# A four-level transformer kernel: self attention by pairs of batches in two halves, and other PSUM banks in the last cross attention

### Which function is being tuned?

```python
# third expert layer (level 2), its first part
h = _rmsnorm(x, attn_norm_w)
qkv = h @ qkv_w + qkv_b                     # 16 query heads, 4 key and value heads of 64
q = _apply_rope(q, sin, cos)
k = _apply_rope(k, sin, cos)
logits = jnp.einsum('bhqd,bhkd->bhqk', q, k) / math.sqrt(DH)
logits = jnp.where(mask, -jnp.inf, logits)  # causal
lse = jax.nn.logsumexp(logits, axis=-1, keepdims=True)
denom_log = jnp.logaddexp(lse, attn_sink.reshape(1, H, 1, 1))
attn = jnp.exp(logits - denom_log)
y = jnp.einsum('bhqk,bhkd->bhqd', attn, v)
x = x + (y @ proj_w + proj_b)
...
# last cross attention (level 3)
kp = jax.nn.relu(jnp.einsum('bsd,de->bse', k, Wk) + bias_k)
vp = jax.nn.relu(jnp.einsum('bsd,de->bse', v, Wv) + bias_v)
scores = jax.nn.relu(jnp.einsum('bqe,bke->bqk', qp, kp))
logits = scores / jnp.sqrt(dk) + mask
out = jax.nn.relu(jnp.einsum('bqk,bke->bqe', logits, vp))
```

### What was edited?

The queries are kept in rows of 64 per batch, and each half of 16 batches is projected, attended and added before the next. The attention takes two batches at a time: batch t of a pair has its scores in partitions 64t to 64t+55. The queries become the stationary matrix (64 columns of it) and the keys, laid out with zeros where the other head's features are, the moving one (112 columns). The mask is added by a bf16 product into the same bank. The softmax works on 128 partitions by 448 elements, two such fronts for each pair. The tiles' zeros are written by GpSimd in the normalisation ahead. The values are projected twice, once for each half of the partitions. In the last cross attention three banks serve the projections and one the turned rows.

```diff
+            @block.gpsimd
+            def _(pool):
+                if clear is not None:
+                    clear(pool)
...
+        self.Q = ph.sb("Q", [P, QC, B // 2, 64])
+        self.KD = ph.sb("KD", [P, KVH, N // 2])
+        self.VS = ph.sb("VS", [P, B // 2, KVH, 2, DH])
+        self.MK = ph.sb("MK", [P, 2, 2, KVH, 2, S])
+        self.SM = ph.sb("SM", [P, 2, QH, 64])
...
+                        for n in range(B // 4):
+                            dve.wait_ge(v_full, n + 1)
+                            for h in range(2):
+                                rows = slice(h * H, h * H + S)
+                                nc.vector.tensor_tensor(VS[rows, 2 * n:2 * n + 2, :, h, :], vps[n % 2][rows, :, :].rearrange("p b (k d) -> p b k d", d=DH),
...
+                            for h in range(2):
+                                rows = slice(h * H, (h + 1) * H)
+                                keys = KD[rows, :, 2 * j * S:(2 * j + 2) * S].rearrange("p k (b s) -> p b k s", s=S)
+                                nc.gpsimd.tensor_copy(MK[rows, j % 2, :, :, h, :], keys).then_inc(s["keys_staged"], 1)
...
+                        def scores(j, f):
+                            if f == 0:
+                                pe.wait_ge(s["keys_staged"], 2 * (j + 1))
+                            if j >= 1:
+                                pe.wait_ge(s["centred"], 2 * (j - 1) + f + 1)
+                            bank = SC[f]
+                            nc.tensor.matmul(bank[:, 0:FW], identb[:, :], maskb[:, :, :].rearrange("p h s -> p (h s)"), start=True, stop=False,
+                                             skip_group_check=True)
+                            for c in range(4 * f, 4 * f + 4):
+                                at = (c - 4 * f) * 2 * S
+                                for t in range(2):
+                                    last = nc.tensor.matmul(bank[t * H:(t + 1) * H, at:at + 2 * S], Q[:, c, 2 * j + t, :],
+                                                            MK[:, j % 2, t, c // 2, :, :].rearrange("p x s -> p (x s)"), start=False, stop=True,
+                                                            tile_position=(0, t * H), skip_group_check=True)
...
+                        def values(j):
+                            for t in range(2):
...
+                                    last = nc.tensor.matmul(OB[t][:, kv * 2 * S:(kv + 1) * 2 * S].rearrange("p (c q) -> p c q", q=S),
+                                                            VS[:, 2 * j + t, kv, :, :].rearrange("p x d -> p (x d)"),
+                                                            PT[:, 2 * kv:2 * kv + 2, t * H:t * H + S], start=True, stop=True)
...
+                            turn(j, 0)
+                            turn(j, 1)
+                            if j + 2 < PAIRS:
+                                scores(j + 2, 0)
+                                scores(j + 2, 1)
+                            values(j)
...
+                        def centre(j, f):
...
+                            V.tensor_reduce(high, scores, AX.X, ALU.max).then_inc(s["topped"], 1)
...
+                            V.tensor_tensor(high, high, sink[:, heads_of(f)], ALU.max).then_inc(s["sunk"], 1)
...
+                            V.tensor_tensor(SM[:, k, heads_of(f), 0:S], scores, wide(top, k, f), ALU.subtract).then_inc(s["centred"], 1)
+                            V.tensor_tensor(es[:, k, heads_of(f)], sink[:, heads_of(f)], high, ALU.subtract).then_inc(s["sink_sub"], 1)
...
+                        def invert(j, f):
...
+                            V.tensor_reduce(sums, SM[:, k, heads_of(f), 0:S], AX.X, ALU.add).then_inc(s["summed"], 1)
...
+                            V.tensor_tensor(sums, sums, es[:, k, heads_of(f)], ALU.add).then_inc(s["added"], 1)
...
+                            V.reciprocal(sums, sums).then_inc(s["inverted"], 1)
...
+        for half in range(2):
+            project(half)
+            attend(half)
+            add_out(half)
...
-        kv = [ph.ps(f"kv{i}", [P, BANK]) for i in range(2)]
+        kv = [ph.ps(f"kv{i}", [P, BANK]) for i in range(3)]
         score = ph.ps("score", [P, NCH, BANK])
-        turn = [ph.ps(f"turn{i}", [P, BANK]) for i in range(2)]
+        turn = ph.ps("turn", [P, BANK])
...
                     turn_rows(j, 0)
+                    if more:
+                        keys(j + 1, 3)
                     turn_rows(j, 1)
                     if more:
-                        keys(j + 1, 3)
+                        keys(j + 1, 4)
                     turn_rows(j, 2)
                     if more:
-                        keys(j + 1, 4)
                         keys(j + 1, 5)
```

More of the change, by code:

```diff
@@ L192, in _, with normalise @@
                 sp.wait_ge(stored, 16 * len(groups))
-def normalise(nc, g, name, src, dst, centre=True, pre=None, again=False, keep=None, gain=None, shift=None):
+def normalise(nc, g, name, src, dst, centre=True, pre=None, again=False, keep=None, gain=None, shift=None, clear=None):
     NT = N // P
@@ L2264, in attention_layout @@
     for name, width in (("w", (QH * DH // P + KVH) * P), ("wv", KVH * DH), ("proj", QH * DH), ("swap", P), ("cos", S), ("sin", S),
-                        ("b", QH * DH // P + KVH), ("bv", KVH * DH), ("sink", QH * DH // P), ("proj_b", 1)):
+                        ("b", QH * DH // P + KVH), ("bv", KVH * DH), ("sink", QH), ("proj_b", 1)):
         out[name] = (at, width)
@@ L2268, in attention_layout, with __init__, clear, self_attention @@
     return out, at
-def self_attention(nc, g, h0, pack, pack_loaded):
-    QC, KC = QH * DH // P, KVH
+class AttentionTiles:
+    def __init__(self, ph):
+        QC = QH * DH // P
+        self.Q = ph.sb("Q", [P, QC, B // 2, 64])
[3 more added lines that the diff above has]
+        self.SM = ph.sb("SM", [P, 2, QH, 64])
+    def clear(self, nc, pool, cleared):
+        nc.gpsimd.memset(self.VS[:, :, :, :, :], 0.0).then_inc(cleared, 1)
+        nc.gpsimd.memset(self.MK[:, :, :, :, :, :], 0.0).then_inc(cleared, 1)
+        nc.gpsimd.memset(self.SM[:, :, :, S:64], 0.0).then_inc(cleared, 1)
+        nc.gpsimd.memset(self.Q[:, :, :, S:64], 0.0).then_inc(cleared, 1)
+        pool.wait_ge(cleared, 4)
+def self_attention(nc, g, h0, pack, pack_loaded, tiles):
+    QC, KC, H = QH * DH // P, KVH, 64
     C = QC + KC
     NQ, NK = QH * DH, KVH * DH
+    FW = QH // 2 * S
+    PAIRS = B // 4
+    HB = NBLK // 2
+    scale = 1.0 / float(np.sqrt(np.float32(DH)))
     layout = attention_layout()[0]
+    Q, KD, VS, MK, SM = tiles.Q, tiles.KD, tiles.VS, tiles.MK, tiles.SM
     def part(name, rows=P):
@@ L2287, in chunks @@
         return t.rearrange("p (c f) -> p c f", f=P)
+    proj, proj_b = chunks(part("proj")), part("proj_b")
+    w, wv, bv, b, cos, sin, swap = chunks(part("w")), part("wv"), part("bv"), part("b"), part("cos"), part("sin"), part("swap")
     with Phase(nc, "sa") as ph:
[L2290 to L2386, removed]
@@ L2388, in self_attention, with members @@
-        with Phase(nc, "saa") as pa:
-            few_keys_attention(nc, g, pa, S, causal, 1.0 / float(np.sqrt(np.float32(DH))), stage, stage_v, score, values, finish, False, sink=sink)
-        project_out(nc, g, "sao", [(proj[:, c, :], Q[:, c, :]) for c in range(QC)], proj_b[:, 0:1], None, h0)
+        ws, bs = ph.sb("ws", [P, C, P]), ph.sb("bs", [P, C])
+        maskb, identb = ph.sb("maskb", [P, QH // 2, S], BF16), ph.sb("identb", [P, P], BF16)
+        sink = ph.sb("sink", [P, QH])
+        def members(t):
+            return t[:, :, :].rearrange("p c (f two) -> p c f two", two=2)
@@ new lines, in project, with _ @@
+        def project(half):
+            with Phase(nc, f"sap{half}") as pp:
+                t1, t2 = pp.sb("t1", [P, 2, TB]), pp.sb("t2", [P, 2, TB])
+                plain = [pp.ps(f"plain{i}", [P, BANK]) for i in range(2)]
+                swapped = [pp.ps(f"swapped{i}", [P, BANK]) for i in range(2)]
+                vps = [pp.ps(f"v{i}", [P, 2, NK]) for i in range(2)]
+                w_swapped, b_full, full, turned, summed, v_full, v_out = (
+                    pp.sem(n) for n in ("w_swapped", "b_full", "full", "turned", "summed", "v_full", "v_out"))
+                with nc.Block() as block:
+                    @block.tensor
+                    def _(pe):
+                        if half == 0:
+                            pe.wait_ge(pack_loaded, 16)
+                            nc.tensor.matmul(swapped[0][:, 0:C], swap, b, start=True, stop=True).then_inc(b_full, 1)
+                            pe.wait_ge(w_swapped, 3)
+                        for n in range(C * HB):
+                            c, blk = n // HB, half * HB + n % HB
+                            x = g.HT[:, blk * TB:(blk + 1) * TB]
+                            if n >= 2:
+                                pe.wait_ge(turned, 2 * n - 2)
+                            nc.tensor.matmul(plain[n % 2][:, 0:TB], w[:, c, :], x, start=True, stop=True).then_inc(full, 1)
```

(118 more changed lines are left out.)

109 lines of the change are left out of this document (added).

### What does the profiler show before the change?

How to read it: one execution, slowest core, us unless ns; L and a number is a source line. 1 busy time by engine, 2 the same in 40 slices (tenths; PEclk the granted TensorE clock), 3 DMA queues, 4 the chain that set the end, 5 groups by cost and what they waited for, 6 DMA issues and landing times. The chain is left out here.

```text
span 2150.9 us, 31357 instructions
## 1 busy us (share of the span) xinstructions
PE 1986.0 (92%) x11698; PEld 1498.1 (70%) x11698; DVE 1127.9 (52%) x1945; ACT 747.8 (35%) x1521; POOL 939.7 (44%) x903
## 2 busy tenths in 40 slices
PE   5997998899789999889998999899998999999898
PEld 3676775888567777644548997577776666667676
DVE  2453332799348888667786553333333333333433
ACT  1443332688334444244003333133332322222232
POOL 0000661677116777332465442055654344443364
PEclk9998998999679999999996555899999999999899
DMA  7882211000100211000000000044442322211210
GB/s 309 331 337 91 76 32 41 1 0 0 32 36 32 64 45 52 18 2 1 33 0 1 0 0 0 20 173 146 141 139 94 123 86 87 87 58 60 87 52 18
DMA packets 49959, 156.17 MB, mean 73 GB/s; under 512 B 4423, under 2 KB 27060, under 8 KB 49188
## 3 DMA queue, kind: packets, MB, share of 16 engines
q1 hardware_dynamic: 49828, 154.43, 19.7%
HBM read 153.10 MB, written 1.32 MB: 72 GB/s over the span
## 5 line engine op out<-in xcount | busy, mean ns | idle before, releaser
L1962 POOL TENSOR_TENSOR f_sg<-f_sg,f_gate 128x448 f32<-128x448 f32 x256 | 300.7, 1175 | 385.0 <-ACT f_sg L1950 198.4
L1979 DVE TENSOR_TENSOR f_h<-f_sg,f_U 128x448 f32<-128x448 f32 x256 | 158.9, 621 | 325.4 <-POOL f_sg L1962 325.4
L1950 ACT ACTIVATE f_sg<-f_G 128x448 f32<-128x448 f32 x256 | 139.7, 546 | 341.7 <-PE f_G L1891 341.7
L2514 POOL TENSOR_SCALAR x_v<-x_v 125x512 f32<-125x512 f32 x96 | 139.8, 1484 | 144.0 <-DVE x_v L2661 144.0
L1889 PE MATMUL f_G<-f_xh,f_wh 128*128 128x448 f32 x256 | 181.2, 708 | 18.5 <-DVE f_xl L1973 18.5
L2106 ACT ACTIVATE f_sg<-f_zc,f1w_vec 128x448 f32<-128x448 f32 x128 | 85.7, 670 | 141.0 <-DVE f_zc L2121 140.5
L2661 DVE TENSOR_TENSOR x_v<-x_kv,x_bvb 125x512 f32<-125x512 f32 x96 | 66.4, 692 | 125.3 <-PE x_kv L2551 125.3
L2630 ACT ACTIVATE x_kT<-x_kv,pack 128x500 f32<-128x500 f32 x96 | 65.0, 677 | 162.1 <-PE x_kv L2540 160.4
L2073 PE MATMUL f_Y<-f_h,f1w_raw 128*128 128x448 f32 x256 | 117.3, 541 | 0.1
L1925 PE MATMUL f_Y<-f_h,f2h_raw 128*128 128x448 f32 x256 | 116.7, 538 | 0.4 <-DVE f_h L1979 0.4
L2121 DVE TENSOR_SCALAR f_zc<-f_G,f_low,f_high 128x448 f32<-128x448 f32 x128 | 94.6, 739 | 37.5 <-PE f_G L2028 35.8
(11 more groups left out here) (447 smaller groups left out, 4639.7 us busy)
## 6 DMA issues: line engine op xcount, KB each, us to landing
f_gate<-gates SPq DMA_DIRECT2D x56, 896.0 KB, 5.1
x_ctxT<-in_ctxT_dram SPq DMA_DIRECT2D x32, 1500.0 KB, 10.7
x_ctx<-in_ctx_rows_dram SPq DMA_DIRECT2D x16, 1536.0 KB, 10.4
f1w_raw<-in_L_ffn_W_dram SPq DMA_DIRECT2D x16, 256.0 KB, 3.0
f2h_raw<-in_L_ffn_W_up_dram SPq DMA_DIRECT2D x64, 64.0 KB, 1.9
f0w_raw<-in_L_ffn_W_dram SPq DMA_DIRECT2D x24, 128.0 KB, 2.2
f3w_WT<-in_f_weights_dram SPq DMA_DIRECT2D x2, 1536.0 KB, 8.1
x1f_cT<-in_cT_x1f_dram SPq DMA_DIRECT2D x1, 2048.0 KB, 7.8
```

Source lines behind the costliest of these rows:

```text
L1950: nc.scalar.activation(sg[:, n % SB, :], G[n % 2][:, 0:TB], ACT.Silu).then_inc(s["silu_done"], 1)
L1962: nc.gpsimd.tensor_tensor(part, part, gate[:, e % GB, block(b)], ALU.mult).then_inc(s["gated"], 1)
L1979: nc.vector.tensor_tensor(h[:, n % HB, :], sg[:, n % SB, :], UP[n % 2][:, 0:TB], ALU.mult).then_inc(s["h_ready"], 1)
L2514: nc.gpsimd.tensor_scalar(vm, vm, 0.0, None, ALU.max).then_inc(s["vals_ready"], 1)
```

### What were the times without the change?

| | |
|---|---|
| median of three runs | 2153.05 us (2147.88 to 2153.94) |
| profiled execution | 2152.76 us, its span 2150.9 us |
| TensorE matmul busy | 1986.0 us, 92% of the span |
| TensorE weight loads busy | 1498.1 us, 70% |
| VectorE / ScalarE / GpSimd busy | 1127.9 / 747.8 / 939.7 us |
| granted TensorE clock, mean | 0.91 of full speed |

### Did it help?

Faster: a run takes 4.2% less time than it did.

| | before | after |
|---|---|---|
| median | 2153.49 us (2147.88 to 2155.0) | 2063.44 us (2062.53 to 2066.11) |
| span of the profiled execution | 2150.9 us | 2064.3 us |
| mean granted clock | 0.91 | 0.949 |
| VectorE busy | 1127.9 us | 1106.0 us |
| GpSimd busy | 939.7 us | 902.3 us |

The kernel takes 0.9578 of the time before (95% interval 0.9559 to 0.9597), some 90 us less.

What follows compares the result with a forecast made beforehand. It expected halved softmax fronts at full clock to set the pairs' pace, with half-clock TensorE as the risk. Minus 67, plus 10, plus 8, minus 6, minus 4 gave minus 59, or 2094 us; it put 2100, range 2076 to 2142.

Steps and rivals of the forecast that it cites:

- The old layout at full clock is paced by VectorE: Old self attention stage: at full clock a batch takes 4.50 us, with VectorE busy 4.63 of 5 us.
- The clock would stay at full in the new layout: New self attention: full clock taken as likelier; otherwise half clock, pairs at 12 us and near 2170 us in all.
- A pair takes 6.5 to 7 us, for which 7 was put in the sum: New self attention: two softmax fronts of 3.3 us make a pair 6.5 to 7 us instead of 12.5.
- The old stage lasts some 197 us: Old self attention stage: some 197 us, to become two halves of 130 us together, minus 67.
- Filling and draining take 9 us a half: New self attention: each half of eight pairs at 7 us has 9 us more for filling and draining.
- The values twice cost 10 us, three more stage ends 8, and the output projection gives 6 back: Self attention: 16 more VectorE value passes plus 10, three stage ends with barriers plus 8, output projection off half clock minus 6.
- A third bank in the last attention gives 4 us: Last cross attention: a third bank wins the key blocks' wait, the single turning bank gives part back, minus 4 us.
- TensorE's own work for a pair: New self attention: TensorE's products for a pair of batches put at 5 us at full clock.

### Why the direction was right and the size wrong

The forecast was 2100 us, at least 2076, against 2153 before; the kernel went from 2153.49 to 2063.44 us. The cause is the self attention's middle stage, which fell from 205.6 to 110.8 us. Two causes of nearly equal size make that up. First, TensorE's clock: in the old stage it fell to half, 1.2 GHz, after some 30 us, and a batch took 6.25 us instead of 4.5. With nothing but an idle product of 448 columns, its result thrown away, added to each batch of the old kernel, the clock stayed at full and the kernel took 2106.86 us; the stage took 159.7 us. That is 46 of the 95 us. Second, the work itself: at full clock two batches took 9.06 us in that old layout and take 5.55 us in the new one, and the stage went from 159.7 to 110.8 us, the other 49. The clock's share is what it is worth in the old layout; the new layout at half clock was not run.

For the attention stage the forecast had 130 us in place of 197, 67 less, where the traces have 95 less. The 28 us between are three steps judged below: the pair (23 us), the length of the old stage (9 us), and the filling and draining, which took 4 us back. Another 6 us is what the forecast put on top of its own sum of 2094 us.

**The old layout at full clock is paced by VectorE.** Held, with the stall named below counted as its busy time. With the idle product halved to 224 columns VectorE stayed busy 38.1 of 40 us and a batch at 4.53 us in the traced execution.

**The clock would stay at full in the new layout.** It did, but by more luck than the forecast allows. It took another pair-wise attention, at 1.00 with TensorE busy 18.96 of 20 us, for a like mix of products. In that one the score products stream 448 columns and weight loads are busy 9.55 of 20 us; in the new stage they stream 112 and weight loads are busy 16.04 of 20 us, a share nearer to the old stage's just before its clock fell (3.76 of 5 us). The new stage shows 1.00 in one steady stretch and 0.91 in another. The runs do not show which property of the new stream of products holds it; they show that more TensorE work for each step did in the old one, and that half as much seems to have done so in one execution of five (2096.6 to 2116.9 us).

**A pair takes 6.5 to 7 us, for which 7 was put in the sum.** This step failed, and it is the largest error: a pair takes 5.55 us, so 16 pairs cost 23 us less than forecast. The estimate of 3.3 us a front (half a pair) had the three long passes right at 0.6 us each; it was the other 1.4 us, for four short operations and waits, that was too much, as the trace leaves some 0.9 us for them. The forecast never asked what made the short operations and waits of the old kernel long. In the old kernel the small maximum with the sink, 8 columns with two operands in SBUF, took 1.50 us, because GpSimd's query staging of 1.72 us ran beside it; alone, in the new layout, it takes 0.17 us. With the clock held by the idle product, 26 of the old stage's 32 took 1.2 to 1.5 us; in the old kernel as it was, mostly at half clock, only four did, so this stall counts in the second cause and not in the first. The change removes that multiply, since the keys, laid out with zeros by plain copies, take over the task of separating the heads. What remains is a wait on the two divisions, 0.42 and 0.33 us a pair. By these rows about 2.1 us of the 3.5 us saved for each pair at full clock are stall and some 1.4 us fewer passes: (1.33 + 0.12) x 2 - 0.75 = 2.15, with 0.12 us for a second small operation, 0.28 instead of 0.16. The stall was shown by adding it back: with one unused multiply of that size on GpSimd a pair, where the old layout had two, the same operation took 1.73 us, a pair 7.05 us and the kernel 2081.92 us. The split between stall and passes is worked out from the rows and was not run by itself.

On this the Trainium skill (SBUF — State Buffer, section "SBUF: two separate sides") says that VectorE and GpSimd share a pair of ports under an exclusive lock, held for a whole instruction, and that a VectorE operation with two SBUF inputs needs it against a GpSimd operation that reads SBUF. The traces agree: in the kernels before and after, every one of these small operations that took longer than its least time ended within 0.02 us of a GpSimd instruction, and the new subtraction, which reads one operand from PSUM, took 0.62 or 0.63 us in all 32 cases, also beside GpSimd's key copies.

**The old stage lasts some 197 us.** This missed as well: it lasts 205.6 us from its first staging to the output projection, 8.6 us more. The forecast does not say between which points it counted, so how it came to be short stays open.

**Filling and draining take 9 us a half.** Nearly: the halves take 55.6 and 55.2 us, eight pairs of 5.55 us make 44.4, which leaves 11. The clock reads 0.63 and 0.69 in the first ten of them, and 0.57 from 1136 to 1140 us, while the first half drains.

**The values twice cost 10 us, three more stage ends 8, and the output projection gives 6 back.** Right in sum, not in its parts: the forecast has +12 us and the traces +9.8. The projection grew by 10.5 us with its own further stage end in it, and the output projection gained 0.7 us, its two stages together. With the idle product the old output projection went only from 28.8 to 26.4 us: the clock had been at half only in its first 5 us (0.52 from 1337 to 1342 us, then 1.00), so 6 us were not there to gain.

**A third bank in the last attention gives 4 us.** Wrong, with little weight in the result. The wait was real and shrank (2.98 to 2.78 us for three key blocks), but with one bank for turned rows each group has to wait for the copy of the one before, and a pair takes 18.12 us instead of 18.08. The last attention took 291.0 us in each of four traces with two banks, and 292.1 to 293.7 us in four with three: it cost 1 to 3 us. With this part put back alone the kernel took 2067.87 us, no less than the 2063.44 us of the whole change, but in its trace 4.5 us of delay stood already at the start of the self attention.

**What paces the new pair.** VectorE first, TensorE next. Another 0.6 us of VectorE work for each pair made it 0.30 us longer, since half of it fell into the wait for the division; another 0.75 us of TensorE work made it 0.38 us longer and left TensorE without a gap. So TensorE's own work for a pair is some 5.2 us (5.93 - 0.75), near the 5 us that the forecast gave it. These are times of a steady pair; over the whole stages the two additions cost only 1.4 and 1.1 us. That relief of one engine alone would give little more is argued from this and was not run.

### What carries over to other kernels?

Before costing a new layout from the durations of the old, look for short operations with long times: an operation of 8 columns at 1.50 us is not work but a stall, and the instruction that ends with it on another engine says whose. Then ask whether its engine sets the pace there; at half clock it did not, and the stall was free. Ask of each instruction that a change removes what it blocked, even if its engine had room. And where a stage of many small products runs at half clock, try an idle product first: here it gave half of the gain of a rewrite in three lines, and a smaller one gave all of it in one execution of five. To judge a change of a few us, compare the stage in several traces: the total carried some 4 us of scatter from stages that nobody had touched.

### What did the runs show of the hardware?

The clock of TensorE fell to half in the old attention while TensorE was never idle for long: the waits in its row were 0.3 to 0.6 us, and it was busy 4.17 of 5 us just before. It then stayed at half for some 180 us, though TensorE's row had no gap (40.00 of 40 us busy from 1200 to 1240 us). With the idle product of 448 columns in that kernel (38.81 of 40 us busy) it stayed at full. Yet the busy share does not tell the two apart. With an unused GpSimd multiply of 1.72 us added to the changed kernel a pair was stretched to 7.05 us, and this window of that kernel reads 29.36 of 40 us at 1.00:

```profile
1103.00:1143.00 40.00, 29.36 (x310) 23.99 (x309) 38.38 (x83) 20.47 (x48) 25.02 (x27) 1.00 0.01 1
```

The new mix of products, 112 columns against 56 for the scores and full rows for the values, holds the clock with a quarter of the time idle. Which property of it does so stays open.

A GpSimd instruction that no one waits for can cost nearly its full length on VectorE: 1.72 us of unused work made a pair 1.5 us longer. The Trainium skill (SBUF — State Buffer, section "Who interferes with whom") says that a VectorE instruction with two SBUF inputs contends with a GpSimd instruction that reads SBUF, and that the order of issue decides which of them is blocked. The rows agree as far as they go: the multiply started at 1119.33 us and the 8-column operation at 1119.34 us, which ended 0.02 us after it. No run here shows the other order.
